# Two-layer perceiver on one core: masks converted a row at a time through HBM, line products moved to VectorE, and the 257th keys and values projected once a layer

## The diff under test

Masks: the first three groups are converted as before. For the other thirteen, the mask is loaded once (128 x 257), converted by GpSimd, its row minimum and scale are computed by VectorE into a 258th column, and the result is stored in HBM (`bias_d`); the four-fold load then reads this bias. The staging buffers lie in `hT`, so all of these stores must have landed before the first expert tile writes there. Lines: products, difference, squares and the final scaling go from GpSimd to VectorE; GpSimd keeps one power, now with exponent -1/2, and VectorE's reciprocal goes. Tails: the 257th context vectors of all groups (128 x 64) are loaded with the weights and projected by two matmuls a layer; each job then copies its four key columns on VectorE (`ktail`). The scheduler's table of steps is changed with this, and all its constants (`STICK`, `EAGER`, `REACH`, `LAG`, `BONUS`, `WHEN`, `WHEN_PART`, `LAG_TILE`) have new values, so the order on every engine is computed anew.

```diff
 # the steps and their estimated durations
-        ... "mask": ((POOL, 3.69), (DVE, 1.35)),
+        ... "mask": ((POOL, 3.69), (DVE, 1.35)) if n < STREAMS else ((POOL, .97), (DVE, .52)), "mload": ((SP, .4),), "mstore": ((SP, .4),),
-        "kvtail": ((PE, .365), (DVE, .25)),
+        "kvtail": ((PE, .36), (DVE, .4)), "ktail": ((DVE, .15),),
-        "lines": ((PE, 3 * MM), (VACT, .38), (POOL, 1.6)),
-        "linesN": ((DVE, .18), (POOL, 2.88)), "linesU": ((DVE, .45), (POOL, .32)),
+        "lines": ((PE, 3 * MM), (VACT, .38), (DVE, 1.3)),
+        "linesN": ((POOL, 2.88),), "linesU": ((DVE, .22),),
...
 # masks: load, conversion, store, and the load of the bias
+                elif kind == "mload":
+                    k = n % NM
+                    wait(sp, staged_out[k], 16 * ((n - STREAMS) // NM))
+                    sp.dma_start(staged[k][:, 0:SK].bitcast(I32), mask_d[JOBS[n][1]].rearrange("b q k -> (b q) k")
+                                 ).then_inc(staged_in[k], 16)
+                elif kind == "mstore":
+                    sp.wait_ge(mask_step, 2 * n + 2)
+                    sp.dma_start(bias_d[JOBS[n][1]], staged[n % NM]).then_inc(staged_out[n % NM], 16)
...
+                sp.wait_ge(staged_out[n % NM], 16 * ((n - STREAMS) // NM + 1))
                 for j in range(J):
-                    sp.dma_start(maskb[s][32 * j:32 * j + 32, :, :],
-                                 mask_d[g].rearrange("b q k -> q b k")).then_inc(mask_in[s], 16)
+                    sp.dma_start(maskb[s][32 * j:32 * j + 32, :, :].bitcast(F32),
+                                 bias_d[g].rearrange("(b q) k -> q b k", b=GB)).then_inc(mask_in[s], 16)
...
+                elif kind == "mask":
+                    k = n % NM
+                    pool.wait_ge(staged_in[k], 16 * ((n - STREAMS) // NM + 1))
+                    nc.gpsimd.tensor_scalar(staged[k][:, 0:SK], staged[k][:, 0:SK].bitcast(I32), 0, BIG, ALU.is_equal,
+                                            ALU.mult).then_inc(mask_bias, 1)
...
                 elif kind == "tup":
                     q = TILE0[n] + m
+                    if q == 0:
+                        for k in range(NM):
+                            dve.wait_ge(staged_out[k], 16 * len([j for j in range(STREAMS, NG) if j % NM == k]))
...
 # lines, from GpSimd to VectorE
-                    nc.gpsimd.tensor_tensor(pa[s], p4[s][:, 0, :], p4[s][:, 1, :],
-                                            ALU.mult).then_inc(lines_pool[s], 1)
...
+                elif kind == "lines":
+                    nc.vector.tensor_tensor(pa[s], p4[s][:, 0, :], p4[s][:, 1, :], ALU.mult).then_inc(lines_vec[s], 1)
+                    nc.vector.tensor_tensor(pb[s], p4[s][:, 2, :], p4[s][:, 3, :], ALU.mult).then_inc(lines_vec[s], 1)
+                    nc.vector.tensor_tensor(ln6[s], pa[s], pb[s], ALU.subtract).then_inc(lines_vec[s], 1)
+                    nc.vector.tensor_tensor(lsq[s], ln6[s], ln6[s], ALU.mult).then_inc(lines_vec[s], 1)
...
+                    nc.vector.tensor_scalar(lss[s][:, :], lss[s][:, :], 1e-24, None, ALU.max).then_inc(lines_vec[s], 1)
...
 # tails, TensorE and VectorE
                 elif kind == "kvtail":
-                    pe.wait_ge(ctx_in[s], i * 16 + 16)
-                    t = GB * KM
-                    nc.tensor.matmul(ps[:, 0:4], w(f"k{l}"), ctxT[s][:, t:t + GB], start=True, stop=True)
-                    nc.tensor.matmul(ps[:, 4:8], w(f"v{l}"), ctxT[s][:, t:t + GB], start=True,
+                    half = NG * GB
+                    nc.tensor.matmul(ps[:, 0:half], w(f"k{l}"), w("ctail"), start=True, stop=True)
+                    nc.tensor.matmul(ps[:, half:2 * half], w(f"v{l}"), w("ctail"), start=True,
                                      stop=True).then_inc(full, 1)
...
+                elif kind == "ktail":
+                    dve.wait_ge(kvtail_done, 2 * l + 1)
+                    if i:
+                        wait_full(dve, ("scores", n - STREAMS, GB - 1), NGR - 1)
+                    nc.vector.tensor_copy(KT[s][:, :, KM], ktail[l][:, g, :]).then_inc(ktail_done[s], 1)
...
 # the scheduler's constants: these and all of BONUS, WHEN, WHEN_PART, LAG_TILE
-STICK = 0.3053
-EAGER, REACH, LAG = 0.00477, 0.0066, -9.24
+STICK = 1.0143
+EAGER, REACH, LAG = 14939.06374, 0.0375, -45.8
```

More of the change, by code:

```diff
@@ L70 @@
 TMAX = max(tiles_in(p) for p in range(NP))
+NM = 3
 NW, NX, NXT, NH, NTH, NY, NR = 5, 4, 3, 3, 2, 4, 2
@@ L123, in step_parts @@
     return {
-        "bo": ((PE, 4 * MM), (DVE, .65)), "mask": ((POOL, 3.69), (DVE, 1.35)),
+        "bo": ((PE, 4 * MM), (DVE, .65)), "mask": ((POOL, 3.69), (DVE, 1.35)) if n < STREAMS else ((POOL, .97), (DVE, .52)), "mload": ((SP, .4),), "mstore": ((SP, .4),),
         "kproj": ((PE, .9), (VACT, .575)), "vproj": ((PE, 4 * MM + .03), (VACT, .47)),
-        "kvtail": ((PE, .365), (DVE, .25)), "ln": ((DVE, .54), (POOL, .79)), "xpb": ((POOL, .43),),
+        "kvtail": ((PE, .36), (DVE, .4)), "ktail": ((DVE, .15),), "ln": ((DVE, .54), (POOL, .79)), "xpb": ((POOL, .43),),
         "lnT": ((DVE, .32), (PE, TR + .02), (VACT, .16)), "qproj": ((PE, MM + .03), (VACT, .26)),
@@ L177, in add @@
             needs[t] += others.get(("pe", "dve", "act", "pool", "sp")[e], [])
-            queue = (kind, e) if kind in OF_PARTS + ("scat", "gath", "mix", "route") else (kind, n, e)
+            queue = (kind, e) if kind in OF_PARTS + ("scat", "gath", "mix", "route", "mask") else (kind, n, e)
             if queue in last:
@@ L191, in attention @@
         if again:
-            add("ctx", n, 0, ("kproj", p, 1, VACT), ("vproj", p, 1, VACT), ("kvtail", p, 0, DVE))
+            add("ctx", n, 0, ("kproj", p, 1, VACT), ("vproj", p, 1, VACT))
         ctx = [("ctx", n, 0, SP)] if again else []
         if l == 0:
-            if again:
-                add("maskin", n, 0, ("soft", p, U - 1, DVE))
-            add("mask", n, 0, *([("maskin", n, 0, SP)] if again else []))
+            if n < STREAMS:
+                add("mask", n, 0)
+            else:
+                k = n - STREAMS
+                add("mload", n, 0, *([("mstore", n - NM, 0, SP)] if k >= NM else []))
+                add("mask", n, 0, ("mload", n, 0, SP))
+                add("mstore", n, 0, ("mask", n, 0, DVE))
+                add("maskin", n, 0, ("mstore", n, 0, SP), ("soft", p, U - 1, DVE))
         for m in range(2):
@@ L201, in attention @@
             add("vproj", n, m, ("kproj", n, 1, PE), *([("pv", p, PAIRS - 1, PE)] if again else []))
-        add("kvtail", n, 0, ("kproj", n, 1, PE))
+        if n == NUMBER[l, 0]:
+            add("kvtail", n, 0, *([("scores", NUMBER[0, NG // 2], 0, PE)] if l else []))
+        add("ktail", n, 0, ("kvtail", NUMBER[l, 0], 0, DVE), *([("scores", p, GB - 1, PE)] if again else []))
         add("ln", n, 0, *x_from, *([("lnT", p, 2, DVE)] if again else []))
@@ L208, in attention @@
         for b in range(GB):
-            add("scores", n, b, *([] if b else [("bq", n, 0, POOL), ("kproj", n, 1, VACT), ("kvtail", n, 0, DVE)]))
+            add("scores", n, b, *([] if b else [("bq", n, 0, POOL), ("kproj", n, 1, VACT), ("ktail", n, 0, DVE)]))
             for u in range(NGR * b, NGR * b + NGR):
-                add("soft", n, u, ("scores", n, b, PE), *([] if u or l else [("mask", n, 0, DVE)]))
+                add("soft", n, u, ("scores", n, b, PE), *([] if u or l else [("mask", n, 0, DVE) if n < STREAMS else ("maskin", n, 0, SP)]))
         for b in range(GB):
@@ L279, in experts @@
             add("tT", p, t, ("xload", p, t, SP), act=old("tup", NXT, PE))
+            if q == 0:
+                slot = [("mstore", n, 0, SP) for n in range(STREAMS, NJ) if JOBS[n][0] == 0]
             add("tup", p, t, ("tT", p, t, VACT), ("wload", p, t, SP), act=old_h(NTH) if l == 0 else slot,
@@ L493, in build_order @@
     return orders, banks, place_of
-STICK = 0.3053
-EAGER, REACH, LAG = 0.00477, 0.0066, -9.24
[L498 to L543, removed]
-         ("xstore", 1, SP): -5185.22, ("ystore", 0, SP): 13215.76, ("ystore", 1, SP): 9209.6}
@@ new lines @@
+BONUS = {("bo", 0, PE): 30982.59, ("bo", 0, DVE): 26340.77, ("bq", 0, POOL): 9380.68, ("bq", 1, POOL): -12888.27,
+         ("ctx", 0, SP): 34794.78, ("ctx", 1, SP): 17030.02, ("gates", 1, DVE): 16070.13,
+         ("gath", 0, POOL): -17487.89, ("gath", 1, POOL): -6663.28, ("jlines", 0, PE): 32425.01,
+         ("jlines", 0, VACT): -342.82, ("kproj", 0, PE): -22153.63, ("kproj", 0, VACT): -18570.12,
+         ("kproj", 1, PE): -25663.01, ("kproj", 1, VACT): -31058.29, ("kself", 0, VACT): 16204.35,
+         ("kself", 1, VACT): 8288.96, ("ktail", 0, DVE): 4287.85, ("ktail", 1, DVE): 7587.24,
+         ("kvtail", 0, PE): -10667.63, ("kvtail", 0, DVE): -22185.29, ("kvtail", 1, PE): -31691.53,
+         ("kvtail", 1, DVE): -12460.73, ("lines", 0, PE): 21093.04, ("lines", 0, DVE): 34766.11,
+         ("lines", 0, VACT): 30675.08, ("linesN", 0, POOL): 26989.18, ("linesT", 0, PE): 5610.42,
```

(118 more changed lines are left out.)

87 lines of the change are left out of this document (36 added, 51 removed).

## What the kernel has to compute

```python
# layer 0, cross-attention
scores = einsum('bhqd,bhkd->bhqk', q, k) * NORM          # k: 257 keys a sequence
scores = scores + where(mask == 0, -1e9, scores)         # unmasked scores are doubled
attn = softmax(scores); ctx = einsum('bhqk,bhkd->bhqd', attn, v)
# layer 0, self-attention: p1, p2 are projections, 4 numbers a head
lines = p1[..., PI] * p2[..., PJ] - p1[..., PJ] * p2[..., PI]   # 6 a head
lines = lines / maximum(norm(lines), 1e-12)
logits = std_logits + einsum('bhic,bhjc->bhij', lines, lines @ J6.T) * plucker_scale
# layer 1: the same cross-attention without mask, self-attention without lines
```

## Baseline

| | before |
|---|---|
| time, median of 3 (lowest, highest) | 963.7 us (961.56, 964.31) |
| profiled execution: own time, span | 964.35 us, 962.5 us |
| TensorE busy (weight loads, which overlap) | 865.0 us, 90% (699.2 us, 73%) |
| VectorE busy | 692.8 us, 72% |
| ScalarE busy | 705.6 us, 73% |
| GpSimd busy | 625.7 us, 65% |
| mean granted TensorE clock | 0.977 |
| chain that ended last | PE 49%, ACT 15%, DVE 14%, POOL 12%, issue 7%, DMA 2% |

### One profiled run, no edit

The page is one execution under the profiler, slowest core; times in us unless marked ns, Lnnn a source line. Parts: engine busy times, 40 slices in busy tenths (PEclk is TensorE's granted clock), DMA queues, the critical chain, the costliest instruction groups (busy, mean ns, idle before and its releaser), DMA issues.

```text
span 962.5 us, 28826 instructions
## 1 busy us (share of the span) xinstructions
PE 865.0 (90%) x9934; PEld 699.2 (73%) x9934; DVE 692.8 (72%) x2269; ACT 705.6 (73%) x2309; POOL 625.7 (65%) x835
## 2 busy tenths in 40 slices
PE   6996989988986999988898999998889999999997
PEld 4675766666764788866666888776666888887897
DVE  3776767776866878787686687797775866665685
ACT  4995788887985956887878767888889785764522
POOL 5587687887798965688658722586578444662540
PEclk9998898998998999999999999999999999999999
DMA  9821110111141267221014176121041355777786
GB/s 254 238 59 31 45 46 23 47 46 45 45 144 35 80 190 202 62 58 45 9 36 145 44 211 180 37 73 54 23 167 34 115 148 174 245 205 235 230 266 202
DMA packets 69485, 108.99 MB, mean 113 GB/s; under 512 B 8608, under 2 KB 48928, under 8 KB 69216
## 3 DMA queue, kind: packets, MB, share of 16 engines
q1 hardware_dynamic: 65632, 99.55, 34.7%
q0 software_dynamic: 3712, 7.61, 2.7%
HBM read 93.63 MB, written 13.50 MB: 111 GB/s over the span
## 4 chain that ended last, share of the span: by engine, by line
PE 49%; ACT 15%; DVE 14%; POOL 12%; issue 7%; DMA 2%; SPq 1%; DVEq 0%; POOLq 0%; ACTq 0%
PE bank L1247 7%; PE bank L1255 7%; PE bank L1122 5%; ACT P L1290 4%; PE bank L1197 4%; PE bank L1115 4%; PE bank L1135 4%; PE bank L1089 3%; ACT PT L1301 3%; ACT P L1293 3%; POOL rows L1039 2%; PE bank L1082 2%; PE bank L1214 2%; POOL lnn L995 2%; ACT P L1322 1%
## 5 line engine op out<-in xcount | busy, mean ns | idle before, releaser
L1122 PE MATMUL bank<-cst,P 128*128 128x128 f32 x1024 | 155.0, 281 | 12.2 <-ACT P L1290 5.5
L1301 ACT COPY PT<-bank 128x512 f32<-128x512 f32 x256 | 155.4, 614 | 13.0 <-PE bank L1122 10.0
L1293 ACT ACTIVATE P<-bank,nmax 128x257 f32<-128x257 f32 x256 | 128.1, 509 | 29.9 <-DVE nmax L1430 29.5
L1290 ACT ACTIVATE P<-P,nmax 128x257 f32<-128x257 f32 x256 | 134.2, 528 | 19.9 <-DVE nmax L1426 19.9
L1122 PEld LDWEIGHTS bank<-cst,P 128*128 128x128 f32 x1024 | 115.0, 144 | 46.0 <-issue 25.2
L1426 DVE CUSTOM_DVE_ANT_0 P<-bank,maskb,mscale 128x257 f32<-128x257 f32 x256 | 111.2, 476 | 11.4 <-PE bank L1115 11.1
L1115 PE MATMUL bank<-KT,spread 32*128 32x257 f32 x1024 | 92.4, 433 | 20.2 <-issue 6.4
L1430 DVE TENSOR_REDUCE nmax<-bank 128x1 f32<-128x257 f32 x256 | 95.9, 413 | 14.1 <-PE bank L1115 13.8
L1255 PE MATMUL bank<-blob,hT 128*128 128x128 f32 x696 | 96.4, 280 | 6.3 <-DVE hT L1588 4.4
L1255 PEld LDWEIGHTS bank<-blob,hT 128*128 128x128 f32 x696 | 85.2, 191 | 14.8 <-issue 9.6
L1247 PE MATMUL bank<-xgT,blob 128*128 128x128 f32 x688 | 91.4, 278 | 4.3 <-issue 2.3
(11 more groups left out here) (153 smaller groups left out, 2187.3 us busy)
## 6 DMA issues: line engine op xcount, KB each, us to landing
blob<-blob_in SPq DMA_DIRECT2D x64, 578.0 KB, 4.3
blob<-blob_in SPq DMA_DIRECT2D x46, 384.0 KB, 3.6
ctxT<-ctx_in SPq DMA_DIRECT2D x32, 514.0 KB, 3.8
maskb<-mask_in SPq DMA_DIRECT2D x64, 128.5 KB, 2.8
xg<-rows SPq DMA_DIRECT2D x86, 64.0 KB, 3.0
made<-yt SPq DMA_DIRECT2D x86, 64.0 KB, 2.8
rows<-xg SPq DMA_DIRECT2D x2, 1472.0 KB, 13.2
wsq<-wsq_in SPq DMA_DIRECT2D x1, 1032.0 KB, 6.1
```

The lines of the kernel that those rows point to most:

```text
L1122: ins = nc.tensor.transpose(ps[:, k * 128:k * 128 + 128], P[s][:, 2 * m + k // 2, (k % 2) * 128:(k % 2) * 128 + 128], ident)
L1290: nc.scalar.activation(P[s][:, m, :], P[s][:, m, :], ACT.Exp, bias=nmax[s][:, m:m + 1], scale=-1.0, accum_out=sums[s][:, m:m + 1]).then_in ...
L1293: nc.scalar.activation(P[s][:, m, :], ps[:, 0:SK], ACT.Exp, bias=nmax[s][:, m:m + 1], accum_out=sums[s][:, m:m + 1]).then_inc(exp_done[s], 1)
L1301: nc.scalar.copy(PT[:, where, m % 2 * 512:m % 2 * 512 + 512], ps[:, :]).then_inc(pt_done[s], 1)
```

## Measured

Change in run time: -0.52%.

| | before | after |
|---|---|---|
| time, median of 20 | 965.1 us | 960.72 us |
| lowest, highest | 961.56, 972.21 us | 955.07, 968.39 us |
| ratio, 95% interval | | 0.9948 (0.9927 to 0.9968) |
| profiled execution: own time, span | 964.35, 962.5 us | 958.32, 956.5 us |
| TensorE busy / idle in the span | 865.0 / 97.5 us | 853.9 / 102.6 us |

The kernel is faster by half a per cent, about 5 us; 944 us, with a range of 930 to 958, was forecast. TensorE lost 11.1 us of busy time and gained 5.1 us of idle time.

A forecast was written before the change was run, and what follows sets the result against it. The prediction took TensorE, busy 90% of the span, as the bound, with waits behind GpSimd in layer 0. Its terms, -14 - 8 + 2 = -20 us, gave a forecast of 944 us, range 930 to 958 us.

The forecast's parts named there:

- A matmul taken out should shorten the end nearly by its slot: TensorE, 90% busy: replacing 64 matmuls of the 257th keys and values, 21.2 us, by four would save 14 us.
- GpSimd's relief: Layer 0: shorter mask conversions and line products moved off GpSimd would cut TensorE's waits behind it, saving 8 us.
- The half from the masks: Thirteen of sixteen mask conversions on GpSimd shrink from 3.72 us to about a quarter, 36 us less GpSimd work.
- The other half: Line products go from GpSimd, 30 us less there, to VectorE, which takes perhaps 12 us and gives back about as much.
- Staging "off the path": Masks through HBM add small transfers at DMA share 0.16 to 0.36, off the path; two microseconds go to new waits.
- the way to a slower kernel: Recomputed static orders crowd masks before the first expert tile; TensorE waits 25 us more in layer 0: 968 us; slower 0.07.

## Afterwards

### Why the prediction was wrong

The direction was right, the size four times too large: 20 us forecast, about 5 measured (960.72 against 965.1 us, ratio 0.9948, 0.9927 to 0.9968). The main cause: the work that the change takes from TensorE does not lie on the path that sets the end. Taking out the per-job tail matmuls alone, with the order of every engine kept (the old order), gave a ratio of 1.0003 (0.9977 to 1.0030); putting the same matmuls back into the kernel after gave 0.9972, 2.3 us above its 0.9948, though TensorE was busy 11.5 us more. The forecast counted 14 us for them, so this step makes up 12 to 14 of the 15 us that are missing. The other terms (8 us from GpSimd, 2 us lost to staging) came out near their sum of 6 us only by luck: a loss of 13 us and a gain of 20 us that the sum did not have nearly cancel.

- **"A matmul taken out should shorten the end nearly by its slot" (14 us).** This step failed, and it was the largest. It was read from TensorE's 90% busy share. But TensorE runs a fixed sequence, and each job's transposes wait for the exponentials of ScalarE, which wait for VectorE's maxima. With the tails gone TensorE reached them sooner and waited: idle time 97.5 to 106.9 us (part of it because that execution was a long one), the wait for the exponentials 5.5 to 9.1 us. The term is worth 0 us in the old order (give or take 2.6) and 2.3 us (give or take 2.7) in the new one. A third pair agrees: beside the relieved GpSimd, in the old order, the tails' change left the ratio where it was (1.0081 and 1.0087) with 18.2 us less TensorE work. The price was too high as well, since the 21.2 us that it started from count overlapping matmuls twice: put back, the same work added 11.5 us to TensorE's busy time. The Trainium skill says in "Perfetto Trace Analysis", section "Identifying the Most-Contended Engine", that the busy share of matmuls is no good measure of how close a kernel is to its roofline, because pipelined matmuls look smaller in the trace. No run here measured that distance; what the runs add is that a share of 90% does not price a matmul taken out either.

- **GpSimd's relief (8 us).** The half from the masks held. With only one of the four sequences of each mask converted and reduced from the fourth group on (the masks of the others left out), the kernel took 960.32 us against 964.72 (0.9943, 0.9919 to 0.9967), so 5.5 us come from the masks. The other half had the wrong sign: with the line products moved to VectorE as well, the ratio was 1.0081 (1.0054 to 1.0108), so in the old order they cost 13 us. I put VectorE's time for them at 12 us and took it as given back by its smaller mask work. It gave back 18.1 us, but the products took 25.6. In the profiled executions TensorE's waits for VectorE's row maxima rose from 1.7 to 7.6 us, so the products stand ahead of softmax steps that TensorE waits for; but its idle time rose by 4.8 us only, and another 8.9 us are the same matmuls taking longer at a lower mean clock (0.963 against 0.973). That the waits brought the clock down is argued, not shown. What the products cost in the new order was not tried.

- **Staging "off the path" (2 us).** Mis-sized. With the staging taken out of the kernel after, its order kept and the later masks left out, the time was 953.38 us (0.9883, 0.9840 to 0.9926), 6.3 us less, give or take 4.6. The argument looked at the DMA's busy share. The trace points to the queues instead: GpSimd and VectorE take their steps in order, so a mask that has not landed stops them (7.9 and 6.0 us between 52 and 78 us) together with the sums and maxima queued behind. TensorE was busy 5.1 us of the ten from 58 us on, instead of 7.7, and its granted clock was then 0.52 instead of 1.00 for 7 us. Not all such waiting is a cost: without the staging GpSimd waited 6.9 us for VectorE in the same stretch. How much of the 6.3 us is waiting and how much the 14 us of conversions on GpSimd and 7 us of minima on VectorE was not parted.

- **The new order.** The sum left it out; it stood only as the way to a slower kernel. It is in fact the largest step, and a gain. The change's work without staging (later masks left out in part) took 973.77 us in the old order (1.0087) and 953.38 us in the new one (0.9883), about 20 us less (give or take 5); the second lacks the last quarter of the mask conversions too (GpSimd busy 552.3 against 565.2 us). The old order is no neutral ground: it was laid out with the old steps in the scheduler's table. So part of the 20 us may be that the new order has room for the line products; that is argued, and was not tried.

The whole, in steps of ratio: shorter masks -0.006, line products on VectorE +0.014, tails 0, the new order -0.020, staging +0.006 to +0.007; together about -0.005. These are steps of one chain from before to after, so they add up by construction; taken in another sequence each could be worth something else. The half per cent is no more than what the shorter mask conversions alone gave in the old order.

### What to carry to other kernels

In a program whose engines follow a fixed order, the busiest engine's time is not a price list: look at what its next instruction waits for, since work taken out ahead of such a wait only lengthens the wait. Before work is moved to a less busy engine, see which steps stand behind it in that engine's queue, and before a round trip through HBM goes into a compute engine's queue, see what stands behind the wait for its landing. Time a change in the old order and in the new one apart: here the order's part (20 us) was larger than that of any piece of work.

### What the runs showed of the hardware

The granted clock goes with much of the difference between these kernels. Its mean over the runs was 0.972 before (17 runs), 0.979 after (20), 0.967 with GpSimd relieved in the old order (7) and 0.982 without staging (4). The clock has two levels (1.2 and 2.4 GHz, a granted clock of 0.50 and 1.00). Span times (1 - clock) is what TensorE lost if it had work all the time that the lower level lasted, so it is the most that this level can have cost directly: 26.5, 20.0, 32.5 and 17.4 us on the mean. From before to after that falls by 6.5 us, while the mean spans differ by 4.4 us (963.3 and 958.9 us). Among the 20 runs of after the span follows it with a correlation of 0.90. So a short wait of TensorE may cost more than its length; no run held the clock to show it. Nor is the clock all: with the shorter mask conversions alone it hardly moved (0.974 against 0.971), and the kernel was 5.5 us faster. In the section "HAM oscillation — how this bites in real kernels" of "TensorE: Matmul & The Clock Gate" the Trainium skill tells of idle gaps that bring the lower level; the traces agree in that the lower level followed a stretch in which TensorE often stood (busy 5.1 of 10 us), though no single gap between 58 and 68 us in the kernel after, as the profile shows them, was over 1.94 us.

Of the line steps that moved to VectorE, the difference of two products (128 x 96 elements) took 0.26 us there in the median but up to 1.12 us, so that its mean was 0.598 us; the same step on GpSimd had taken 0.388 us. The Trainium skill, in "SBUF — State Buffer", section "SBUF: two separate sides", says that a VectorE instruction with two inputs in SBUF and a GpSimd instruction that reads SBUF exclude each other. The trace of after fits. Seven of the sixteen differences took 0.98 to 1.12 us, and each of these began while GpSimd's product of 128 x 512 elements (L1003) was running and ended 0.11 to 0.12 us after it; the other nine began before that product, beside another GpSimd instruction or beside none, and took 0.26 us. One stretch shows both, a difference (L1507) begun just before the product and the squares (L1509) begun during it (start, length):

```profile
75.62 0.26 DVE L1507 TENSOR_TENSOR P<-P 128x96 f32<-128x96 f32 x1
75.91 0.98 DVE L1509 TENSOR_TENSOR P<-P 128x96 f32<-128x96 f32 x1
```

```profile
75.68 1.09 POOL L1003 TENSOR_TENSOR spread<-qs,cst 128x512 f32<-128x512 f32 x1 [0.55 <-ACT qs L1329]
```

So part of what the lines cost on VectorE, 25.6 us where 12 had been put down, is waiting for GpSimd inside the instruction.
